# One attention-and-convolution kernel: the qkv stage's casts spread over other engines, and the range stage's products taken eight at a time

## What was changed

In qkv, VectorE writes k with the four windows of a block innermost (four adjacent bf16, read from int8 at a distance of 49 bytes), where it wrote one window after the other at a distance of 32 bytes. The widening of the 64 rows of q goes from VectorE to ScalarE, the widening of v from ScalarE to GpSimd (with an addition of one element ahead of it), and the stores from GpSimd's DMA queue to SyncE's. In range, eight products of one of the three groups share a PSUM slot of four banks, there are two such slots, the running extremes are eight times as wide, and they are folded at the end.

```diff
-                        for j in range(3):
-                            n = 3 * b + j
+                        for j in (1, 0, 2):
+                            n = 3 * b + (1, 0, 2).index(j)
...
-                        act.wait_ge(vev, 8 * i + 4 * k + b + 1)
-                        if not first:
+                        act.wait_ge(qev, 24 * i + 12 * k + 3 * b + 1)
+                        if not first and b == 0:
                             act.wait_ge(st[k], 16 * ND * i)
-                        dst = sv[k][:].rearrange("p o j (h e) -> p o j h e", e=H1)[:, :, 2 * b:2 * b + 2, :, 0:HD]
-                        for o in range(2):
-                            last = nc.scalar.copy(dst[:, o], v8[b % 2][:, 2 * o:2 * o + 2, :].rearrange("p a (h e) -> p a h e", e=HD))
-                        last.then_inc(vcv, 1)
+                        nc.scalar.copy(sq[k][0:64, 1, :, 4 * b * N:4 * (b + 1) * N],
+                                       i8[b % 2][0:64, 1, :].rearrange("p (o n) -> p o n", o=2)).then_inc(qcs, 1)
...
+                    for b in range(UB):
+                        pool.wait_ge(vev, 8 * i + 4 * k + b + 1)
+                        nc.gpsimd.tensor_tensor(tick[:, UB * k + b + 1:UB * k + b + 2], tick[:, 0:1], tick[:, 0:1], ALU.add)
+                        dst = sv[k][:].rearrange("p o j (h e) -> p o j h e", e=H1)[:, :, 2 * b:2 * b + 2, :, 0:HD]
+                        for o in range(2):
+                            last = nc.gpsimd.tensor_copy(dst[:, o], v8[b % 2][:, 2 * o:2 * o + 2, :].rearrange("p a (h e) -> p a h e", e=HD))
+                        last.then_inc(vcv, 1)
...
-                        for j, r0, r1 in ((0, 0, P), (1, 0, 64)):
-                            v.tensor_copy(sq[k][r0:r1, j, :, 4 * b * N:4 * (b + 1) * N],
-                                          q4[r0:r1, j, :].rearrange("p (o n) -> p o n", o=2)).then_inc(qcv, 1)
+                        v.tensor_copy(sq[k][:, 0, :, 4 * b * N:4 * (b + 1) * N], q4[:, 0, :].rearrange("p (o n) -> p o n", o=2))
                         for j, r0, r1 in ((1, 64, P), (2, 0, P)):
-                            v.tensor_copy(sk[k][r0:r1, j - 1, :, 0:N, 4 * b:4 * b + 4].rearrange("p o n a -> p o a n"),
-                                          q4[r0:r1, j, :].rearrange("p (o a n) -> p o a n", o=2, a=PAIRS)).then_inc(qcv, 1)
+                            last = v.tensor_copy(sk[k][r0:r1, j - 1, :, 0:N, 4 * b:4 * b + 4],
+                                                 q4[r0:r1, j, :].rearrange("p (o a n) -> p o n a", o=2, a=PAIRS))
+                        last.then_inc(qcv, 1)
...
-        ps = c.enter_context(nc.psum_tensor("range_psum", [P, 4, 4, 256], F32))
+        ps = c.enter_context(nc.psum_tensor("range_psum", [P, 2, 4, 512], F32))
...
+                        for y in range(EIGHT):
+                            j = x % (UP // EIGHT) * EIGHT + y
+                            last = nc.tensor.matmul(ps[:, x % 2, y // 2, y % 2 * 256:y % 2 * 256 + HG * N],
+                                                    kt[k][:, g].rearrange("p o n -> p (o n)")[:, j::UP],
+                                                    q[k][:, g, :, j * N:(j + 1) * N], start=True, stop=True)
+                        last.then_inc(prod, 1)
...
-            link(v.memset(ext[0][:], -3.0e38))
+            link(v.memset(many[0][:], -3.0e38))
...
-                            v.tensor_tensor(e[:], ps[:, j % 4, 0:G, 0:HG * N], e[:], op).then_inc(done, 1)
+                            v.tensor_tensor(e[:, g], ps[:, x % 2].rearrange("p a (b c) -> p (a b) c", b=2)[:, :, 0:HG * N], e[:, g], op).then_inc(done, 1)
...
+            for half in (4, 2, 1):
+                for e, op in ((many[0], ALU.max), (many[1], ALU.min)):
+                    link(v.tensor_tensor(e[:, :, 0:half], e[:, :, 0:half], e[:, :, half:2 * half], op))
```

More of the change, by code:

```diff
@@ L382, in phase_qkv @@
         dg = sb("v_scale_diag", [P, 2, P], F32)
+        tick = sb("v_tick", [1, 1 + 2 * UB], F32)
         vrow = sb("v_scale_row", [P, C], F32)
@@ L388, in phase_qkv @@
         ones, vr, ch = s.sem("xu_ones"), s.sem("v_row_psum"), s.sem("p1b_chain")
-        qmm, qev, qcv = s.sem("qk_product"), s.sem("qk_rounded"), s.sem("qk_placed")
+        qmm, qev, qcv, qcs = s.sem("qk_product"), s.sem("qk_rounded"), s.sem("qk_placed"), s.sem("q_rest_placed")
         vmm, vev, vcv = s.sem("v_product"), s.sem("v_rounded"), s.sem("v_placed")
@@ L401, in unit, with store @@
                     sp.dma_start(xi[k][0:CK], src).then_inc(ld[k], 16)
+                    if not first:
+                        store(i - 1, k)
+            def store(i, k):
+                sp.wait_ge(qcv, UB * (2 * i + k + 1))
+                sp.wait_ge(qcs, UB * (2 * i + k + 1))
+                sp.wait_ge(vcv, UB * (2 * i + k + 1))
+                u = bass.ds(2 * i + k, 1)
+                qd = s.qd[u].rearrange("u f o n -> (u f) o n")
+                kd = s.kd[u].rearrange("u f o n -> (u f) o n")
+                vd = s.vd[u].rearrange("u o n j f -> n (u o) j f")
+                kk = sk[k][:].rearrange("p c o n j -> p c o (n j)")
+                sp.dma_start(qd[0:P], sq[k][:, 0]).then_inc(st[k], 16)
+                sp.dma_start(qd[P:C], sq[k][0:64, 1]).then_inc(st[k], 16)
+                sp.dma_start(kd[0:64], kk[64:P, 0]).then_inc(st[k], 16)
+                sp.dma_start(kd[64:C], kk[:, 1]).then_inc(st[k], 16)
+                for pl in range(2):
+                    sp.dma_start(vd[:, :, pl * 8:pl * 8 + 8, :], sv[k][pl * N:(pl + 1) * N]).then_inc(st[k], 16)
             peeled(sp, IMG, unit)
+            store(IMG - 1, 0)
+            store(IMG - 1, 1)
+            for k in range(2):
+                sp.wait_ge(st[k], 16 * ND * IMG)
         @blk.gpsimd
@@ L406, in _ @@
             link = chain(pool, ones)
+            link(nc.gpsimd.memset(tick[:], 0.0))
             for k in range(2):
@@ L413, in unit @@
                 for k in range(2):
[L414 to L426, removed]
+                    if not first:
+                        pool.wait_ge(st[k], 16 * ND * i)
+                    for b in range(UB):
[5 more added lines that the diff above has]
+                        last.then_inc(vcv, 1)
             peeled(pool, IMG, unit)
-            for k in range(2):
-                pool.wait_ge(st[k], 16 * ND * IMG)
         @blk.tensor
         def _(pe):
-            pe.wait_ge(ones, 6)
+            pe.wait_ge(ones, 7)
             pe.wait_ge(ch, 2)
@@ L468, in unit @@
                         if not (first and k == 0 and b < 2):
-                            act.wait_ge(qcv, 4 * (8 * i + 4 * k + b - 1))
-                        for j in range(3):
-                            n = 3 * b + j
+                            act.wait_ge(qcv, 8 * i + 4 * k + b - 1)
+                            act.wait_ge(qcs, 8 * i + 4 * k + b - 1)
+                        for j in (1, 0, 2):
+                            n = 3 * b + (1, 0, 2).index(j)
                             act.wait_ge(qmm, 24 * i + 12 * k + n + 1)
@@ L492, in _ @@
             link(v.tensor_copy(vrow[:, P:C], pq[:, 1, 0:64]))
-            dve.wait_ge(ones, 6)
+            dve.wait_ge(ones, 7)
             def unit(i, first):
@@ L541, in phase_range @@
     nc = s.nc
+    EIGHT = 8
+    GRPS = G * UP // EIGHT
     with ExitStack() as c:
@@ L544, in phase_range @@
         q, kt = s.q, s.kt
-        ext = [sb(n, [P, G, HG * N], F32) for n in ("p_max", "p_min")]
+        many = [sb(n, [P, G, EIGHT, HG * N], F32) for n in ("p_max8", "p_min8")]
+        ext = [m[:, :, 0, :] for m in many]
         oh = sb("onehot", [P, 2, N, PITCH], F32)
@@ L574, in unit @@
                     if not first:
-                        sp.wait_ge(prod, UP * (2 * i + k - 1))
+                        sp.wait_ge(prod, GRPS * (2 * i + k - 1))
                     load_qk(s, sp, u, q[k], kt[k], ld[k])
@@ L585, in _ @@
             nc.gpsimd.partition_all_reduce(bs[:, 1, :], bs[:, 0, :], P, RMAX).then_inc(ar, 1)
-            pool.wait_ge(ch, 18)
+            pool.wait_ge(ch, 24)
             nc.gpsimd.partition_all_reduce(col(s, T1), col(s, T0), P, RMAX).then_inc(ar, 1)
-            pool.wait_ge(ch, 33)
+            pool.wait_ge(ch, 39)
             nc.gpsimd.partition_all_reduce(col(s, T1), col(s, T0), P, RMAX).then_inc(ar, 1)
@@ L606, in unit @@
                     pe.wait_ge(ld[k], 16 * NLOAD * (i + 1))
[L607 to L610, removed]
+                    for x in range(GRPS):
+                        if not (first and k == 0 and x < 2):
+                            pe.wait_ge(emin, GRPS * (2 * i + k) + x - 1)
+                        g = x // (UP // EIGHT)
+                        for y in range(EIGHT):
[4 more added lines that the diff above has]
+                        last.then_inc(prod, 1)
             peeled(pe, IMG, unit)
@@ L632, in _ @@
                                flat[:, 512:512 + 7 * HEADS].rearrange("p (m h) -> p m h", h=HEADS)))
-            link(v.memset(ext[1][:], 3.0e38))
```

(24 more changed lines are left out.)

## The program it belongs to

```
qkv = quant_linear(xw, Wqkv, bqkv)
q, k, v = jnp.split(qkv, 3, axis=2)
q = fq(q * SCALE)
k = fq(k)
v = fq(v)
...
attn = jnp.einsum('bhmc,bhnc->bhmn', q, k)
...
attn = fq(attn) + bias[None]
attn = fq(attn)
```

## Where the time went without the edit

| what | value |
|---|---|
| time, median of 3 | 5646.66 us (5645.17 to 5656.78) |
| profiled execution | 5641.34 us, span 5639.0 us |
| TensorE, VectorE, ScalarE, GpSimd busy over the span | 76%, 77%, 53%, 27% |
| qkv stage, blocks running | about 462 to 900 us |
| range stage, products running | 959.5 to 1657 us |
| ScalarE widening of v in qkv, 98x384 each, x256 | 118.6 us, 511 ns |
| GpSimd tensor_scalar of a later stage, 128x3072 f16 from f32, x32 | 90.5 us, 2827 ns |

### One profiled run, no edit

One profiled execution on the slowest core, in us unless ns is written; L12 is line 12 of the kernel. 1 busy time (PEld: TensorE's weight loads), 2 busy tenths in 40 slices (PEclk: granted clock), 3 DMA queues, 4 the chain that ended last, 5 costly groups with the idle time before them and its releaser, 6 DMA issues. The chain is left out here.

```text
span 5639.0 us, 117675 instructions
## 1 busy us (share of the span) xinstructions
PE 4267.6 (76%) x40394; PEld 2607.0 (46%) x40394; DVE 4318.8 (77%) x7490; ACT 3015.7 (53%) x5346; POOL 1539.3 (27%) x1649
## 2 busy tenths in 40 slices
PE   0787995555548777777774566699759999999999
PEld 0334553222226666666664444344334555555454
DVE  6898996999999888888886555000079999999986
ACT  0764672000008777777773556344355666666664
POOL 1103331000006555555554322000022222222220
PEclk9996555555559999999997777899969999999999
DMA  7864664333333332332332677788711222222222
GB/s 298 218 171 128 197 193 115 64 65 63 66 55 80 80 82 75 81 82 75 80 82 69 247 286 245 270 289 286 254 57 60 93 85 86 83 81 83 78 72 66
DMA packets 226218, 724.24 MB, mean 128 GB/s; under 512 B 34954, under 2 KB 132746, under 8 KB 205194
## 3 DMA queue, kind: packets, MB, share of 16 engines
q1 hardware_dynamic: 182346, 524.67, 32.4%
q0 software_dynamic: 43584, 195.21, 10.1%
HBM read 428.25 MB, written 291.50 MB: 128 GB/s over the span
## 5 line engine op out<-in xcount | busy, mean ns | idle before, releaser
L866 ACT ACTIVATE attn_int<-p_psum,scalars 128x588 int8<-128x588 f32 x512 | 384.8, 752 | 1045.6 <-PE p_psum L534 1020.9
L789 POOL TENSOR_TENSOR exp_lo<-exp,exp_hi 128x294 f16<-128x294 f32 x1024 | 779.6, 785 | 559.5 <-ACT exp_hi L860 556.6
L1551 PE MATMUL out_psum<-gelu_hi,w_parts 128*128 128x448 f16 x2016 | 605.3, 355 | 58.0 <-DVE w_parts L1727 30.9
L534 PE MATMUL range_psum<-q_diag,k_diag 128*128 128x196 bf16 x1536 | 364.8, 373 | 330.8 <-DVE p_min L652 328.7
L885 DVE SCALAR_TENSOR_TENSOR logit_int<-attn_int,scalars,bias_products 128x588 f16<-128x588 int8 x512 | 502.7, 982 | 124.7 <-ACT attn_int L866 96.4
L1623 DVE BATCH_NORM_STATS2 ln_stats<-z_img 128x6 f32<-128x192 f32 x448 | 125.9, 343 | 557.4 <-DMA z_img<-zd 556.9
L1587 ACT ACTIVATE gelu_pair<-h_psum,b_rows,w_unscale 128x448 f32<-128x448 f32 x448 | 324.8, 729 | 412.8 <-PE h_psum L1503 248.8
L831 PE MATMUL o_psum<-a_v,exp_hi 128*128 128x34 f16 x6144 | 383.1, 179 | 209.7 <-DVE a_o L909 191.5
L1287 PE MATMUL conv_psum<-c_in,toeplitz 128*128 128x448 f16 (+1 forms) x2304 | 469.7, 366 | 60.8 <-DMA dwb<-in_L_conv_dw_b_dram 60.6
L1503 PE MATMUL h_psum<-ln_parts_T,w_hi 128*128 128x448 f16 x2016 | 493.8, 354 | 18.8 <-DVE w_in L1686 16.9
L1551 PE MATMUL out_psum<-gelu_lo,w_parts 128*128 128x448 f16 x1344 | 475.7, 354 | 0.0
(11 more groups left out here) (313 smaller groups left out, 10008.2 us busy)
## 6 DMA issues: line engine op xcount, KB each, us to landing
k_diag<-kd SPq DMA_DIRECT2D x128, 384.0 KB, 5.1
toeplitz<-gd SPq DMA_DIRECT2D x48, 1024.0 KB, 16.5
yd<-y_out POOLq DMA_DIRECT2D x16, 2880.0 KB, 26.9
c_in<-yd SPq DMA_DIRECT2D x24, 1920.0 KB, 9.2
zd<-c_out POOLq DMA_DIRECT2D x24, 1792.0 KB, 13.7
z_img<-zd SPq DMA_DIRECT2D x16, 2688.0 KB, 9.2
x_chunk<-in_x_dram SPq DMA_DIRECT2D x12, 3136.0 KB, 9.9
x_img<-in_x_dram SPq DMA_DIRECT2D x16, 2352.0 KB, 16.0
```

The costliest lines, as they stand in the source:

```text
L534: last = nc.tensor.matmul(out[:, g, 0:HG * N], kt[:, g].rearrange("p o n -> p (o n)")[:, j::UP], q[:, g, :, j * N:(j + 1) * N], start=True ...
L789: last = nc.gpsimd.tensor_tensor(el[r][:, :, 2 * a, 0:N], src[:, :, a], eh[r][:, :, 2 * a, 0:N], ALU.subtract)
L866: nc.scalar.activation(a1[l % 2][:].rearrange("p (g n) -> p g n", g=G), pp[:, 0:G, 0:HG * N], ACT.Copy, scale=col(s, CP)).then_inc(a1d, 1)
L1551: last = nc.tensor.matmul(po[:, t, 0:TCH], w, hx[:, f, cols], start=f == 0 and x == 0, stop=f == NF - 1 and x == len(steps) - 1)
```

## A guess before measuring

VectorE was taken to bound qkv and range before, TensorE to limit qkv after. 5647 us less 65 for qkv and 20 for range gave about 5560 us, range 5490 to 5618.

## Measured

Faster: a run takes 1.7% less time than it did.

The changed kernel takes 5548.45 us, median of 4 (5546.82 to 5562.33), against 5651.72 us for the kernel before in the same comparison: ratio 0.9834, 95% interval 0.9811 to 0.9856, 103 us less. The two profiled executions differ by 93 us (spans 5639.0 and 5545.9 us). Two marks in the traces split those 93 us. The first VectorE instruction of range, the memset of the one-hot tile, starts at 919.1 us before and at 854.0 us after: 65 us are gained by then. The first VectorE instruction of attention starts at 1671.5 us before and 1582.8 us after, 24 us more. The last 4 us lie in stages whose code is the same.

What follows compares the result with a forecast made beforehand.

Steps and rivals of the forecast that it cites:

- The sum: Whole kernel: 5647 us less 65 for qkv less 20 for range, about 5560 us.
- Who bounds the stages before: qkv and range before the change: VectorE sets the pace, busy 98% in qkv and nearly all the time in range.
- The k casts, 0.45 to 0.5 us each once they write runs of four: qkv, VectorE: each k cast falls from 1.01 us to 0.45 to 0.5, the cost being writes 32 bytes apart.
- VectorE then needs about 2.4 us a block, so TensorE becomes the limit: qkv after the change: VectorE needs about 2.4 us a block; TensorE limits, without gaps at 1.2 GHz.
- About 2.85 us a block: qkv: TensorE's clock between 1.2 and 2.4 GHz gives about 2.85 us a block, 65 us gained over 128 blocks.
- ScalarE 2.0 us, GpSimd about 1.1 us a block: qkv after the change: ScalarE needs 2.0 us a block, GpSimd about 1.1 at 0.92 ns an element.
- Range: Range stage: products 689 to 653 us, memsets add about 7 us, six folds about 9; net gain 20 us.
- The way to a slower kernel: qkv: k casts reading and writing across distances take 2 us each, about 5850 us; chance of slower 0.04.

## Looking back

### Why the prediction held in its sum and failed in one step

The kernel got faster mainly because VectorE's casts of k in qkv now write four adjacent values instead of one every 32 bytes: undisturbed, a cast of 392 elements a row takes 502 ns where it took 1014. VectorE makes two such casts in each of the 128 blocks of qkv, one of 64 rows and one of 128. With the rest of the change kept and only that order put back, the kernel took 5658.28 us, about as long as before (1.002); with it, 5548.45 us. The range stage of attention adds 22 to 24 us of its own, by the marks in the traces. The other parts of the change to qkv, taken together, work against the gain: with the old order of k and all else as changed, range began 51 us later than in the kernel before (970.5 against 919.1 us).

**The sum.** The prediction was 5647 less 65 for qkv less 20 for range, 5560 us. The traces show 65 us less up to the start of range and 24 us less for range. That qkv gives the 65 us of the forecast is in part luck. Over the blocks, from the first to the last v rounding, it is 58 us (3.385 us a block before, 2.93 after), set by another engine than forecast; 7 us more come behind the last block, which the forecast had not counted. There, 23.2 us passed before from the last v rounding to range, and 15.7 after; from the end of the last store's issue to the first instruction of range it was 13.3 us with the stores on GpSimd's queue and 7.2 with them on SyncE's. No run moved the stores alone. With the new qkv stage alone the kernel was 65 us faster (0.9876), with the new range stage alone 19 to 45 us (0.9943).

**Who bounds the stages before: right.** VectorE was put down as the limit of both, 98% busy in qkv. TensorE was busy for 99.80 of 100 us there as well, but over the whole of qkv VectorE waited for it only once, 3.6 us at the start.

**The k casts, 0.45 to 0.5 us each once they write runs of four: half right.** The 128-row cast measured 502 ns, so the writes 32 bytes apart had been the cost, and the reads now 49 bytes apart cost little: against 353 ns for the plain q cast of as many elements, reads and the short runs together add 0.15 us. The Trainium skill's Advanced Engine Details and Errata, Memory Cachelines, says that SBUF accesses are penalised when each falls in another 16-byte line. The trace agrees for the writes (1009 against 502 ns in two kernels that differ only in this order) and hardly for these reads: each falls in another line, and they cost at most the 0.15 us. The 64-row cast, though, measured 1265 ns.

**"VectorE then needs about 2.4 us a block, so TensorE becomes the limit": wrong.** This is the step that failed. VectorE stayed the limit, busy for 99.07 of 100 us, at 2.93 us a block. What I had not put into its sum is that the casts of v, moved to GpSimd, start beside a cast of k and hold it up for 0.75 us in every block, 96 us over 128 blocks. With GpSimd's v casts left out but for sixteen elements, the same cast took 519 ns and the kernel 5500.92 us. Only 47 us came back, since the waits for the stores (52.0 us on VectorE, 60.1 us on ScalarE) then ended last. The 2.4 us was off by itself as well: 3.36 us less 0.3 for the q cast and 1.07 for the two k casts is 2.0 us, and undisturbed the four instructions measured 2.18 us.

**"About 2.85 us a block", from a clock between its levels: the number near, the reason wrong.** The measured 2.93 us is VectorE's own work and wait. The granted clock did rise in qkv, between 700 and 800 us from 0.50 to a mean of 0.84 of 2.4 GHz, and had to: TensorE's columns alone, 6x392 and 8x192 a block, need 3.24 us at 1.2 GHz. But it allowed the gain and did not set it. With the v casts left out the clock was 0.84 in the same stretch as well, and a block took 2.63 us.

**ScalarE 2.0 us, GpSimd about 1.1 us a block: right.** They measured 1.54 + 0.51 us, and 0.23 + 0.94 us. GpSimd's casts took 1.30 ns an element (498 ns for 384), where the rate taken from its later conversion was 0.92. The totals were near; that an engine off the limit can lengthen the work of the one on it was missed.

**Range: right, term by term.** 1024 instructions became 384. From the first to the last start of p_max a pair of them takes 648.6 us / 191 = 3.396 us, so 192 pairs take 652 us; before it was 692.0 us / 511 = 1.354 us, 693 us for 512 pairs. That is 41 us less against 36 predicted. The two memsets take 3.98 us each where they took 0.55, 7 us more as predicted, and the six folds 9.5 us (9 predicted). Net, 24 us against 20. TensorE ran at the lower clock, 0.50, in this stage before and after, and waited for VectorE both times.

**The way to a slower kernel**, k casts of 2 us each that suffer from the distances in both reads and writes, did not come about: 0.50 us undisturbed, 1.27 us beside GpSimd.

### What to carry to other kernels

Order a cast so that what it writes is adjacent, even if what it reads is then far apart: here that halved the instruction. When work is moved from the limiting engine or its neighbours to GpSimd, look at what VectorE starts in the same moment; an engine with plenty of idle time can still lengthen the busiest one. Compare the durations of instructions of like shape within one kernel, then their neighbours in the order of time: two casts at 502 and 1265 ns gave this one away, while the busy share of 99% hid it. Ask also whether each part of a change earns its place: no run left the widening of v on ScalarE with k in runs of four. There ScalarE would need about 2.5 us a block and VectorE as much, an estimate from the traces (1.54 us for its three roundings and 0.93 for the two v casts on ScalarE; 2.18 us undisturbed and about 0.3 for the 64-row q cast on VectorE), against the 2.93 us measured.

### What the runs showed of the hardware

- A GpSimd cast that starts 0.01 to 0.03 us ahead of a VectorE SBUF-to-SBUF cast, with a second one behind it, holds that cast up through both: 1265 to 1280 ns instead of 490 to 520. The other way round, a GpSimd addition of one element, 0.18 us with no VectorE instruction beside it, took 0.65 us when the k cast of 128 rows was put first and started meanwhile. In the changed kernel it took 0.23 us: it begins inside the q cast and ends 0.04 us behind it. The Trainium skill's SBUF — State Buffer, Who interferes with whom, says of a VectorE instruction in a two-port mode, which a cast can enter, that it shares a pair of ports with GpSimd, that whichever issues first has it for the whole instruction, and that the other is fully blocked. The trace agrees that one of the two waits for the other's end; no run shows the mode.
- The order of the starts alone does not tell who waits. With the two k casts swapped, the addition began 0.11 us ahead of the 128-row cast and was the one that waited; that cast had begun 0.08 us before the q cast ahead of it ended. In the changed kernel the 64-row cast begins 0.01 us behind the end of the q cast, and there the addition and the two GpSimd casts came first. So VectorE seems to keep its turn as long as its next instruction begins before the last one ends. All 768 additions in the six traces that have them fit: 747 began beside such an unbroken run of VectorE instructions and ended 0.04 to 0.06 us behind its end; the other 21 began beside none, or 4 ns before the end of one, and took 0.18 us. GpSimd keeps its turn likewise: VectorE did not get in between its two casts. No run was made to test this by itself.
- The Trainium skill's SBUF — State Buffer, Who interferes with whom, also says that a VectorE instruction with at most one input in SBUF, outside the two-port modes, does not contend with GpSimd. Here the addition started inside the v rounding, which reads PSUM and one row in SBUF, and lasted 1.03 us when GpSimd was made to begin on v only after the k casts: 901 ns on average in that kernel, 1036 ns in the median and 182 ns at the least, where no VectorE instruction ran beside it. In the changed kernel, where it begins when the v rounding has ended, it was 234 ns. In a block of that kernel, the q cast behind the v rounding began 0.64 us after the addition, when an undisturbed addition would have been over. By the measurement the v rounding held it up too; GpSimd's spans are rough in such traces, so the size is less certain than the direction.
- Stages with unchanged code differed between kernels by more than I had thought: from the first VectorE instruction of attention to the end took 3963.1 us in the changed kernel (5545.9 less 1582.8), 3949.6 us with only the order inside the k casts put back (5649.4 less 1699.8) and 3979.3 us with the two k casts swapped (5565.9 less 1586.6); in the kernel before it was 3967.5 us (5639.0 less 1671.5). Marks inside a trace were the steadier measure for a change of 20 us.
